# The order of the first loads and the first units of Q in a linear-attention layer on eight cores

### Which function is being tuned?

```python
xn = layernorm(x)                      # x: (4, 2048, 2048) f32
Q = relu(xn @ Wq.T + bq);  K = relu(xn @ Wk.T + bk);  V = xn @ Wv.T + bv   # 16 heads of 128
decay = exp(-pos / 2048);  Q = Q * decay;  K = K * decay
KV = einsum('bhnd,bhne->bhde', K, V);  Ksum = K.sum(tokens)
out = einsum('bhnd,bhde->bhne', Q, KV) / (einsum('bhnd,bhd->bhn', Q, Ksum) + 1e-6)
s = out @ Wo.T + bo
g = silu((layernorm(xn) * ln_weight + ln_bias) @ sign(weight).T * max(abs(weight)) * gamma + beta)
y = x + s * g
```

### What does the change do?

There are now four buffers of x tiles; the fourth lies where the sign matrix of a later stage is held. SyncE loads x tiles 0 to 3 (the constants after tile 0); GpSimd asks for Wq slices 0 and 1 when x tile 2 has landed, x tiles 4 and 5 wait for slice 0, slices 2 and 3 for x tile 5, and x tiles 6 and 7 for slice 2. ScalarE begins with a square root on a constant and takes the two exponentials behind the eighth tile. TensorE computes units 0 to 2, transposes tile 4, computes unit 3, transposes tile 5, and then computes the first 256 tokens of units 4 to 7, transposes tiles 6 and 7, and computes the second 256 tokens of units 4 to 7. ScalarE's and VectorE's orders follow; VectorE takes the statistics of tiles 4 and 5 together, copies both, and then does the same for 6 and 7. Units from 8 on are as before.

```diff
-NXF = 3
+NXF = 4
...
-        xf = [at(f"xf{i}", (128, D), F32, R1_O + 8192 * i) for i in range(NXF)]
-        xn = [at(f"xn{i}", (128, D), BF16, R1_O + 8192 * NXF + 4096 * i) for i in range(2)]
+        xf = [at(f"xf{i}", (128, D), F32, R1_O + 8192 * i if i < 3 else SG_O) for i in range(NXF)]
+        xn = [at(f"xn{i}", (128, D), BF16, R1_O + 24576 + 4096 * i) for i in range(2)]
...
@@ -157,9 +157,11 @@
 
             load_x(0)
             E.dma_start(out=cst[:, :], in_=ap["consts"][:, :]).then_inc(sem["c_in"], 16)
-            load_x(1)
-            load_x(2)
-            for i in range(3, 8):
+            for i in range(1, 4):
+                load_x(i)
+            for i in range(4, 8):
+                E.wait_ge(sem[f"wq{2 * (i // 6)}_in"], 16)
                 E.wait_ge(sem["xnd"], i - NXF + 1)
                 load_x(i)
             E.dma_start(out=epsd[:, :], in_=ap["pos_r"].to_broadcast([128, TOWN])).then_inc(sem["pos_in"], 16)
...
@@ -216,13 +218,15 @@
                             in_=ap["wv"][dt * 128:(dt + 1) * 128, j * 2048:(j + 1) * 2048]
                             ).then_inc(sem["wv_in"], 16)
 
-            for dq in range(4):
-                load_q(dq)
             E.memset(epsc[:, :], EPS_LN).then_inc(sem["cst"], 1)
             E.memset(ones[:, :], 1.0).then_inc(sem["cst"], 1)
             for b in range(2):
                 E.memset(Vx[b][:, :].rearrange("p (h c) -> p h c", c=129)[:, :, 128:129],
                          1.0).then_inc(sem["cst"], 1)
+            for dq in range(4):
+                E.wait_ge(sem["x2_in" if dq < 2 else "x1_in"], 16 if dq < 2 else 32)
+                load_q(dq)
             for dq in range(4, KC):
                 E.wait_ge(sem["q_mm"], q_units_to(dq - 4))
                 load_q(dq)
...
@@ -272,18 +276,27 @@
                 E.activation(out=QO[:, dq * TOWN + tt * 512:dq * TOWN + (tt + 1) * 512], in_=pm[u % 4][:, :],
                              func=AF.Relu, bias=cst[:, C_BQ + dq:C_BQ + dq + 1]).then_inc(sem["q_ev"], 1)
 
-            E.wait_ge(sem["c_in"], 16)
-            E.activation(out=decf[:, :], in_=cst[:, C_POS:C_POS + TT], func=AF.Exp,
-                         scale=-1.0 / SEQ).then_inc(sem["exp"], 1)
+            E.wait_ge(sem["cst"], 1)
+            E.sqrt(out=warm[:, :], in_=epsc[:, :])
             normalise(0)
             for i in range(1, 4):
                 normalise(i)
                 trans_out(i - 1)
             trans_out(3)
-            for u in range(4):
-                normalise(4 + u)
+            normalise(4)
+            normalise(5)
+            for u in range(3):
                 q_out(u)
-                trans_out(4 + u)
+            trans_out(4)
+            q_out(3)
+            trans_out(5)
+            normalise(6)
+            normalise(7)
+            trans_out(6)
+            trans_out(7)
+            E.wait_ge(sem["c_in"], 16)
+            E.activation(out=decf[:, :], in_=cst[:, C_POS:C_POS + TT], func=AF.Exp,
+                         scale=-1.0 / SEQ).then_inc(sem["exp"], 1)
             E.wait_ge(sem["pos_in"], 16)
             E.activation(out=epsd[:, :], in_=epsd[:, :], func=AF.Exp, scale=1.0 / SEQ).then_inc(sem["exp"], 1)
             for u in range(4, 10):
...
@@ -400,19 +413,20 @@
 
             stats(0)
             scales(0)
+            E.wait_ge(sem["c_in"], 16)
             E.tensor_copy(out=idb[:, :], in_=idf).then_inc(sem["idb"], 1)
             for i in range(1, 4):
                 stats(i)
                 scales(i)
                 trans_out(i - 1)
             trans_out(3)
-            stats(4)
-            scales(4)
-            for i in range(5, 8):
+            for i in (4, 6):
                 stats(i)
                 scales(i)
-                trans_out(i - 1)
-            trans_out(7)
+                stats(i + 1)
+                scales(i + 1)
+                trans_out(i)
+                trans_out(i + 1)
             for i in range(8, TT):
                 stats(i)
                 scales(i)
...
@@ -517,6 +531,20 @@
                     name, n = bank_evicted(u - 4)
                     E.wait_ge(sem[name], n)
 
+            def q_half(u, j):
+                dq, tt = q_unit(u)
+                if j == 0:
+                    bank_wait(u)
+                t0 = tt * 512 + j * 256
+                for kc in range(KC):
+                    m = E.matmul(out=pm[u % 4][:, j * 256:(j + 1) * 256],
+                                 lhsT=WQ[dq % 4][:, kc * 128:(kc + 1) * 128],
+                                 rhs=XT[:, kc * SEQ + t0:kc * SEQ + t0 + 256],
+                                 start=(kc == 0), stop=(kc == KC - 1))
+                if j:
+                    m.then_inc(sem["q_mm"], 1)
             def q(u):
                 dq, tt = q_unit(u)
                 E.wait_ge(sem[f"wq{dq % 4}_in"], 16 * (dq // 4 + 1))
...
@@ -569,12 +597,20 @@
                 transposes(i)
             E.wait_ge(sem["tea"], 4)
             E.wait_ge(sem["tev"], 4)
-            for u in range(4):
+            for u in range(3):
                 q(u)
-                transposes(4 + u)
-            E.wait_ge(sem["tea"], 8)
-            E.wait_ge(sem["tev"], 8)
-            for u in range(4, NU):
+            transposes(4)
+            q(3)
+            transposes(5)
+            for j in range(2):
+                E.wait_ge(sem["tea"], 6 + 2 * j)
+                E.wait_ge(sem["tev"], 6 + 2 * j)
+                for u in range(4, 8):
+                    q_half(u, j)
+                if j == 0:
+                    transposes(6)
+                    transposes(7)
+            for u in range(8, NU):
                 q(u)
                 if u >= 11 and u % 2 and u < 27:
                     transposes(8 + (u - 11) // 2)
```

More of the change, by code:

```diff
@@ L97, in build_program @@
             ("sd", (128, TT), F32, 64), ("rstd", (128, TT), F32, 64), ("nmr", (128, TT), F32, 64),
-            ("r12", (128, 8), F32, 32), ("epsc", (128, 1), F32, 32), ("ks", (128, 4), F32, 32),
+            ("r12", (128, 8), F32, 32), ("epsc", (128, 1), F32, 32), ("warm", (128, 1), F32, 32), ("ks", (128, 4), F32, 32),
             ("maxg", (128, KC + 1), F32, 96), ("s11r", (1, 130), F32, 544), ("s11c", (128, 1), F32, 32),
@@ L108, in build_program @@
         cst, idb, decf, mv, sd, rstd, nmr = (misc[k] for k in ("cst", "idb", "decf", "mv", "sd", "rstd", "nmr"))
-        r12, epsc, ks, maxg, s11r, s11c, gsc, ones = (
-            misc[k] for k in ("r12", "epsc", "ks", "maxg", "s11r", "s11c", "gsc", "ones"))
+        r12, epsc, warm, ks, maxg, s11r, s11c, gsc, ones = (
+            misc[k] for k in ("r12", "epsc", "warm", "ks", "maxg", "s11r", "s11c", "gsc", "ones"))
         idf = cst[:, C_ID:C_ID + 128]
```

### What does the profiler show before the change?

One profiled execution on the slowest core, in us unless ns is written; L12 is line 12 of the kernel. 1 busy time (PEld: TensorE's weight loads), 2 busy tenths in 40 slices (PEclk: granted clock), 3 DMA queues, 4 the chain that ended last, 5 costly groups with the idle time before them and its releaser, 6 DMA issues.

```text
span 882.1 us, 10996 instructions; the slowest of 8 cores (878.2 to 882.1 us)
## 1 busy us (share of the span) xinstructions
PE 831.8 (94%) x4179; PEld 391.8 (44%) x4179; DVE 375.2 (43%) x435; ACT 235.2 (27%) x296; POOL 35.9 (4%) x73
## 2 busy tenths in 40 slices
PE   0489999999999999999999999999988999999997
PEld 0344544444444444444444444444433444444443
DVE  3541443022680453424552334542357778044433
ACT  3472554111211112111111111111323444281000
POOL 1001100000100000000000000000030000000000
PEclk9999999999999999999999999999998999999999
DMA  8748995140600702405207015020089994154441
GB/s 210 223 97 195 230 240 100 28 69 0 95 14 1 108 1 45 64 1 69 40 0 108 2 27 81 1 96 1 1 162 248 237 248 156 42 198 143 144 159 79
DMA packets 19923, 87.34 MB, mean 99 GB/s; under 512 B 2208, under 2 KB 2336, under 8 KB 15776
## 3 DMA queue, kind: packets, MB, share of 16 engines
q0 software_dynamic: 9216, 33.56, 24.4%
q1 hardware_dynamic: 10656, 53.08, 18.8%
HBM read 111.80 MB, written 8.39 MB: 136 GB/s over the span
## 4 chain that ended last, share of the span: by engine, by line
PE 88%; DMA 6%; ACT 2%; DVE 2%; issue 2%; DVEq 0%; ACTq 0%; SPq 0%; POOLq 0%
PE pm L609 25%; PE pm L590 25%; PE pm L637 13%; PE pm L624 10%; PE pm L525 10%; DMA WS<-ws 2%; PE kvp L561 2%; DMA xf<-x 1%; PE pt L508 1%; ACT xn L261 1%; DMA WQ<-wq 1%; DMA m_cst<-consts 1%; PE pt L546 1%; PE pt L542 1%; DVE m_bst L346 1%
## 5 line engine op out<-in xcount | busy, mean ns | idle before, releaser
L609 PE MATMUL pm<-WV,XT 128*128 128x512 bf16 x1024 | 230.7, 379 | 0.0
L590 PE MATMUL pm<-WK,XT 128*128 128x512 bf16 x1024 | 223.8, 379 | 0.0
L590 PEld LDWEIGHTS pm<-WK,XT 128*128 128x128 bf16 x1024 | 100.0, 98 | 119.9
L609 PEld LDWEIGHTS pm<-WV,XT 128*128 128x128 bf16 x1024 | 98.4, 98 | 110.5
L525 PE MATMUL pm<-XT,WQ 128*128 128x512 bf16 x512 | 115.6, 385 | 3.0 <-DVE XT L360 2.6
L624 PE MATMUL pm<-x2T,SG 128*128 128x512 bf16 x512 | 115.2, 386 | 3.3 <-ACT SG L339 3.3
L637 PE MATMUL pm<-QO,WO 128*128 128x512 bf16 x512 | 111.0, 379 | 0.0
L374 DVE RECIPROCAL m_dd<-m_dd 128x512 f32<-128x512 f32 x32 | 107.3, 3353 | 3.6 <-DVE m_dd L371 0.5
L306 ACT ACTIVATE KS<-m_Kt,m_decf 128x512 bf16<-128x512 f32 x64 | 46.3, 723 | 194.6 <-DVE m_Kt L435 194.6
L435 DVE TENSOR_TENSOR m_Kt<-pm,m_bkB 128x512 f32<-128x512 f32 x64 | 44.1, 690 | 125.9 <-PE pm L590 125.9
L313 ACT CAST m_Vx<-pm 128x512 bf16<-128x512 f32 x64 | 37.7, 589 | 189.1 <-PE pm L609 185.8
(11 more groups left out here) (59 smaller groups left out, 324.2 us busy)
## 6 DMA issues: line engine op xcount, KB each, us to landing
xf<-x SPq DMA_DIRECT2D x16, 1024.0 KB, 11.5
WS<-ws SPq DMA_DIRECT2D x16, 1024.0 KB, 10.9
WQ<-wq POOLq DMA_DIRECT2D x16, 512.0 KB, 16.0
WK<-wk POOLq DMA_DIRECT2D x16, 512.0 KB, 15.7
WV<-wv POOLq DMA_DIRECT2D x16, 512.0 KB, 13.4
WO<-wo POOLq DMA_DIRECT2D x16, 512.0 KB, 45.0
xres<-xT SPq DMA_DIRECT2D x16, 512.0 KB, 4.3
yT<-outF SPq DMA_DIRECT2D x16, 512.0 KB, 2.9
```

The lines of the kernel that those rows point to most:

```text
L590: m = E.matmul(out=pm[u % 4][:, :], lhsT=XT[:, kc * SEQ + tc * 128:kc * SEQ + (tc + 1) * 128], rhs=WK[:, kc * 512:(kc + 1) * 512], start=( ...
L609: m = E.matmul(out=pm[u % 4][:, :], lhsT=XT[:, kc * SEQ + tc * 128:kc * SEQ + (tc + 1) * 128], rhs=WV[:, kc * 512:(kc + 1) * 512], start=( ...
```

### What were the times without the change?

| | before |
|---|---|
| time, median of 3 runs | 883.45 us |
| time of the profiled execution | 883.68 us |
| its span, slowest core | 882.1 us |
| spans of the eight cores | 878.2 to 882.1 us |
| TensorE busy | 831.8 us (94%) |
| VectorE / ScalarE / GpSimd busy | 43% / 27% / 4% |
| chain that ended last: TensorE / DMA | 88% / 6% |
| granted TensorE clock | 0.995 to 0.997 of full speed |
| matmuls of Q (line 525), 512 of them | 115.6 us, 385 ns each, 3.0 us idle before them |

### What happened to the run time?

Change in run time: +0.47%.

The changed kernel takes 887.49 us, against 883.45 us before: a ratio of 1.0047 (95% interval 1.0029 to 1.0064), 4 us slower.

What follows compares the result with a forecast made beforehand. TensorE, busy 94% of the span, sets the end, so the change is worth unit 8's shift from 77.36 us: some 8 us won in front, mostly spent before unit 4's end, the rest idling; unit 8 near 77, 883.8 us, range 879.5 to 887.5.

Steps and rivals of the forecast that it cites:

- The front: Start up to unit 0: VectorE, not x tile arrival, paces tiles 0 to 3; unit 0 near 31, some 8 us won.
- The sum for tile 3: VectorE at the start: 7.7 us, 3 us for tile 0's scales and three 4.4 us cycles; statistics start near 20.5.
- Where it goes: Units 0 to 4: VectorE begins tile 6 only near 50 us, after copying tile 5; unit 4 ends near 65, before 66.6.
- The fifth slice: Unit 4's end to unit 8: 10.8 us as before, plus 1 us for x tile 9; unit 8 begins near 77.
- The step that failed: Ahead of unit 8: TensorE idles some 5 us; a slow unit 8 afterwards was left out of the 883.8 us.
- the likeliest case: Whole kernel: unit 8 begins near 77, nothing won to speak of, 883.8 us; chance of the same time 0.37.
- the side case: Unit 8 after the idle time runs like unit 0, 6.41 instead of 3.62 us: 886.3 us; chance of slower 0.33.

### Why was the prediction wrong?

**The main cause.** The changed kernel is 0.47% slower (887.49 against 883.45 us) because TensorE waits 6.5 us for the fifth Wq slice ahead of unit 8, the first unit that uses it, and then works at a granted clock of 0.59 for the next 6.9 us, which costs 2.8 us more (16.75 instead of 13.97 us for units 8 to 11). With a buffer of its own for that slice, and nothing else changed but the times of the slice loads that go with it, the wait and the slow unit disappear and the kernel takes 879.90 us, a ratio of 0.9955 to the kernel before. At the start 7.4 us are won (unit 0 begins at 31.89 instead of 39.27 us). When unit 7 ends, 4.3 us of them are left (72.63 instead of 76.94 us); the wait and the slow unit behind it spend these and 4.5 us more.

**The front: right, but not by the sum as written.** The prediction said that with the x tiles first VectorE paces tiles 0 to 3, and that unit 0 starts near 31 us. It started at 31.89 instead of 39.27 us, and tile 3's statistics followed tile 2's work without a wait. With the loads put back as before and everything else kept, unit 0 started at 38.89, so it is the loads, with their fourth buffer, that win this. The sum for tile 3 does not come out, though: 7.7 us, 3 us and three cycles of 4.4 make 23.9, and not 20.5; without the 3 us they make 20.9. Tile 3's statistics started at 21.95, three cycles of 4.7 us behind tile 0's at 7.82. That unit 0 came so near is in part luck.

**Where it goes: right in kind.** The prediction said that most of it is spent because tiles 6 and 7 are begun only behind the copy of tile 5, and that unit 4 ends near 65 us, against 66.6 before. It ended at 67.00. Tile 6's statistics started at 51.09 us, directly behind VectorE's other work and with no wait for a transfer; unit 0 was 0.9 us later than estimated; and unit 4's second half took 3.18 us where 1.8 was assumed, because the granted clock was 0.81 there.

**The fifth slice: right in kind, and nearly in size.** The prediction put 10.8 us from the end of unit 4 to unit 8, and 1 us more because another load shares that time, so that unit 8 would start near 77 us. On the slowest core it was 12.1 us (67.00 to 79.10); that the other load is the reason was not tried. Unit 8 came 2 us late because unit 4 had ended 2 us late. The neighbour core needed only 7.9 us (its unit 4 ended near 65.6, half a microsecond before it asked for the slice at 66.10; unit 8 started at 73.53). The sum reckoned with one core; the kernel's time is that of the latest of eight. The spans split into 875 to 876 and 884 to 886 us, where before all lay between 878 and 882.

**The step that failed.** The prediction put the idle time ahead of unit 8 into its sum at its length alone, and the slow clock behind it at nothing. It foresaw some 5 us of idle time, and that unit 8 might then run like unit 0, 2.8 us longer, which gives 886.3 us. But it took that for the way to the other side and made the likeliest case one in which the idle time costs nothing more: 883.8 us. It happened as in the side case: 6.5 us of idle time, then 2.8 us lost. Unit 8's start 1.7 us later (79.10 instead of 77.36) and those 2.8 us make 4.5; TensorE's wait for the sign matrix later on fell from 3.29 to 2.55 us and gives 0.7 back; 3.8 us are left, and the profiled spans differ by 3.5 (885.6 and 882.1). The 887.49 us lie at the very end of the stated range, 879.5 to 887.5; the 1.2 us beyond the side case's 886.3 fit unit 8's later start less what the sign matrix gave back.

The profile before had the evidence: unit 0, after a front with little work for TensorE, took 6.41 us where unit 1 took 3.62. The Trainium skill, "TensorE: Matmul & The Clock Gate", section "What's actually happening", says that the lower clock is the state after idleness and that activity releases the higher one; the trace agrees, with 0.59 granted behind the 6.5 us and 1.00 from 86 us on.

**What the prediction did not separate: the two parts of the change.** With the load order alone, and units 4 to 7 whole, the kernel took 885.56 us (ratio 1.0010, 0.9999 to 1.0021): no gain either. There the wait stands ahead of unit 3: tile 6 lands at 50.5 us, since its load waits for slice 2 and that one for tile 5, and TensorE waits 8.5 us for it. When tiles 6 and 7 were let off waiting for slice 2, the same order took 879.70 us (ratio 0.9939, 0.9920 to 0.9959); of the 3.6 us by which its slowest core's span was shorter than before, 1.7 arose in the stage with the sign matrix and are not shown to come from the loads. With the halves alone (units 4 to 7 computed in two passes of 256 tokens), and the loads as before, it was 895.36 us, with 7.6 us of waiting for the fifth slice. So the halves are a loss by themselves. With the new loads they dodge the late tile 6, at the price of leaving three halves (5.6 us) where three whole units (10.3 us) had covered the load of the next slice; where that slice had a buffer of its own, the two parts together were faster than before (879.90 us).

**What stays open.** How much time the kernel would win if the clock alone stayed up: 24 matmuls put into the wait left 2.1 to 2.7 us idle on the late cores, where unit 8 began no earlier, and the time did not fall (889.08 us). Which core of a pair is late changes from run to run (in one run a pair came out even, 882.1 and 882.3 us), and what decides it was not tried. ScalarE's new order of first functions was in every variant and was not tried alone.

### What carries over to other kernels?

When buffers are reused, the distance from the last use of a buffer to the first use of its next content is a cover for that load. A reordering that splits or moves the last use must keep the cover as long as the load (here 11 us against 5.6 us of work), or give the next content a buffer of its own. An idle gap of TensorE can cost more than its length: look what the units behind such a gap took, and put that into the sum. And reckon with the slowest core: here one core of each pair gained by the change (875 to 876 us) and the kernel still lost.

### What did the runs show of the hardware?

Small waits cost the clock sometimes and sometimes not. Behind 2.70 us of waiting two units took their 7.07 us (kernel after, core 3), and behind 2.60 us four units took 13.97 us; but behind 2.38 us the four took 15.66 us (both with 24 matmuls put into the longer wait). Behind 4.44 us one unit took 6.32 us instead of 3.62 (tiles 6 and 7 not waiting for a slice), behind 6.47 us the four took 16.75 (kernel after).

Neighbouring cores split. In the profiled run of the kernel after, one core of each pair came out 8 to 10 us ahead of the other, and in other runs it was the other core. By stretches, core 3 and then core 2 (the last number is GB/s):

```profile
16.00:31.00 15.00, 5.68 (x49) 4.99 (x50) 8.12 (x18) 9.83 (x9) 0.94 (x2) 1.00 0.86 223
```

```profile
16.00:31.00 15.00, 5.59 (x48) 4.88 (x48) 8.13 (x19) 10.48 (x9) 1.21 (x2) 1.00 0.84 193
```

The core that is ahead moves 223 GB/s in this stretch, its neighbour 193, with DMA engines about as busy; over all pairs it is 221 to 226 against 170 to 195. Before the change, when these loads did not wait for one another in this way, all eight cores moved 246 to 252 there. But that chain of loads is not needed for a split: with the loads as before and only the halves, cores 0, 1, 4 and 5 moved 251 to 253, and unit 8 still began at 84.8 and 85.5 us on cores 0 and 4 and at 80.9 and 81.2 on cores 1 and 5. The Trainium skill, "HBM Reference", section "Specifications (TRN2)", says that the two cores of a pair share one memory's bandwidth. The split by pairs agrees with that; no run here had one core of a pair alone.
